# Index copies on VectorE, last span's scatters by choice, paddings on two queues, four banks for turned rows

### What is the reference?

```python
x = x + 0.5 * experts(layernorm(x))
x = x + attn_and_ffn(layernorm(x))
x = x + 0.5 * experts(layernorm(x))

def experts(x, gate_w, W, ...):
    logits = clip(x @ gate_w.T, -50, 50)
    top_w, top_idx = top_k(logits, 2)          # two choices for each token
    rw = softmax(top_w)
    ...                                        # a 512x512 matrix for each of 8 experts
    return sum over the two choices of rw * (x @ matrix[top_idx])
```

### What was edited?

VectorE copies the index of a block out of the loaded rows, three blocks ahead of the block it adds; GpSimd did it ahead of each gather. The last span's scatters go all of the first choice first, then the second's, each with its own semaphore, and the loads of the first choice's blocks wait for the first choice's scatters and paddings alone. The paddings are issued from two queues (SyncE's and ScalarE's), half of the experts each, first choice first. The last span's turned rows go to the four accumulator banks, one each, where they went through one bank in turn; TensorE does all four turns first.

```diff
-    LEAD = 2
+    LEAD, AHEAD = 2, 3
...
+        def pad(eng, k, part):
+            for ke in range(k * E + part, (k + 1) * E, 2):
+                row = eng.snap(eng.value_load(pad_i[0:1, ke:ke + 1], min_val=0, max_val=(2 * E - 1) * REGION + TOK))
+                eng.dma_start(slots[bass.ds(row, P), :], slots[SPARE:SPARE + P, :]).then_inc(pads[k], 16)
...
# SyncE
-                for ke in range(2 * E):
-                    row = sp.snap(sp.value_load(pad_i[0:1, ke:ke + 1], min_val=0, max_val=(2 * E - 1) * REGION + TOK))
-                    sp.dma_start(slots[bass.ds(row, P), :], slots[SPARE:SPARE + P, :]).then_inc(pads, 16)
+                for k in range(2):
+                    pad(sp, k, 0)
...
-                sp.wait_ge(gone_last, 2 * TS * 16)
-                sp.wait_ge(pads, 32 * E)
+                sp.wait_ge(gone_last[0], TS * 16)
+                sp.wait_ge(pads[0], 16 * E)
...
+                    if isinstance(n, int) and n == HALF:
+                        sp.wait_ge(gone_last[1], TS * 16)
+                        sp.wait_ge(pads[1], 16 * E)
...
# GpSimd
-                    for t in range(TS):
-                        for k in range(2):
+                    for k in range(2):
+                        for t in range(TS):
                             pool.indirect_dma_start(slots, ...)
...
                 def gather(n, r, q, k):
-                    pool.wait_ge(xt_in[r], q * 16 + 16)
-                    wait(pool, sent_out[r], q * 16)
-                    pool.sem_inc(ordered, 1)
-                    pool.tensor_copy(idx[r][:], xt[r][:, D + 1:D + 2].bitcast(I32)).then_inc(idx_in, 1)
                     pool.wait_ge(idx_in, n + 1)
...
# ScalarE
-                    act.copy(xT[:, :, n % 2 * P:(n % 2 + 1) * P], ps_T[:]).then_inc(copied, 1)
+                    bank = ps_T[:] if n < NT - TS else last_T[n % TS]
+                    act.copy(xT[:, :, n % 2 * P:(n % 2 + 1) * P], bank).then_inc(copied, 1)
...
+                act.wait_ge(pad_rows, 1)
+                act.wait_ge(spare_s, 16)
+                for k in range(2):
+                    pad(act, k, 1)
...
# VectorE
+                def take_index(n, r, q):
+                    dve.wait_ge(xt_in[r], q * 16 + 16)
+                    wait(dve, sent_out[r], q * 16)
+                    dve.sem_inc(ordered, 1)
+                    dve.tensor_copy(idx[r][:], xt[r][:, D + 1:D + 2].bitcast(I32)).then_inc(idx_in, 1)
+
                 def add(n, r, q, k):
+                    m = n + AHEAD
+                    if not isinstance(n, int) or m < 2 * HALF:
+                        take_index(m, (r + AHEAD) % RING, q + (r + AHEAD) // RING)
                     m = n + 1
                     if not isinstance(n, int) or m < 2 * HALF:
                         take_x_low(m, (r + 1) % RING)
...
+                for n in range(AHEAD):
+                    take_index(n, n, 0)
                 take_x_low(0, 0)
...
# TensorE
+                    final = isinstance(s, int) and s == NSP
...
+                    if final:
+                        pe.wait_ge(added, NSP)
+                    else:
+                        wait(pe, copied, s * TS + t - TS)
...
-                for f in range(3, 10):
-                    route(NSP, 1, f)
+                for t in range(TS):
+                    turn(NSP, 1, t)
+                multiply(NSP, 0)
+                multiply(NSP, 1)
+                turn_back(NSP, 0)
+                turn_back(NSP, 1)
+                count(NSP)
```

More of the change, by code:

```diff
@@ L1551, in feed_forward @@
         idx = [sb(f"idx{r}", [P, 1], I32) for r in range(RING)]
+        last_T = [t[:].rearrange("p (kc n) -> p kc n", kc=KC) for t in acc]
         ps_X = [t[:].rearrange("p (kc n) -> p kc n", kc=KC) for t in (ps_g, ps_u)]
@@ L1559, in feed_forward @@
             sem(n) for n in ("turned", "copied", "multiplied", "taken", "scored", "clipped", "chose", "counted", "placed", "vec"))
-        pads, end, far_s, m_in, spare_s, gone_last, blank, labels, tab_s = (
-            sem(n) for n in ("pads", "end", "far", "m_in", "spare", "gone_last", "blank", "labels", "tab"))
+        end, far_s, m_in, spare_s, blank, tab_s, pad_rows = (
+            sem(n) for n in ("end", "far", "m_in", "spare", "blank", "tab", "pad_rows"))
+        gone_last = [sem(f"gone_last{k}") for k in range(2)]
+        pads = [sem(f"pads{k}") for k in range(2)]
         xt_in = [sem(f"xt_in{r}") for r in range(RING)]
@@ L1642, in _ @@
                         fetch(e)
-                sp.wait_ge(placed, NSP + 1)
+                sp.wait_ge(pad_rows, 1)
                 sp.wait_ge(spare_s, 16)
-                for ke in range(2 * E):
-                    row = sp.snap(sp.value_load(pad_i[0:1, ke:ke + 1], min_val=0, max_val=(2 * E - 1) * REGION + TOK))
-                    sp.dma_start(slots[bass.ds(row, P), :], slots[SPARE:SPARE + P, :]).then_inc(pads, 16)
+                for k in range(2):
+                    pad(sp, k, 0)
                 sp.wait_ge(gone[0], NSP // 2 * 2 * TS * 16)
                 sp.wait_ge(gone[1], (NSP // 2 - 1) * 2 * TS * 16)
-                sp.wait_ge(gone_last, 2 * TS * 16)
-                sp.wait_ge(pads, 32 * E)
                 sp.wait_ge(tab_s, 2)
-                sp.wait_ge(m_in, 16 * E)
+                sp.wait_ge(gone_last[0], TS * 16)
+                sp.wait_ge(pads[0], 16 * E)
                 def load(n, r, q, k):
@@ L1689, in _ @@
                     pool.wait_ge(placed, r + 1)
-                    src, signal = (bt[u], gone[u]) if r < NSP - 1 else (bt[0], gone_last)
-                    for t in range(TS):
-                        for k in range(2):
+                    src = bt[u] if r < NSP - 1 else bt[0]
+                    for k in range(2):
+                        for t in range(TS):
                             pool.indirect_dma_start(slots, bass.IndirectOffsetOnAxis(ap=sent[u][:, k, t:t + 1], axis=0),
-                                                    src[:, t, 1 - k:1 - k + ROW], None).then_inc(signal, 16)
+                                                    src[:, t, 1 - k:1 - k + ROW], None).then_inc(gone[u] if r < NSP - 1 else gone_last[k], 16)
                 pool.wait_ge(x_out[0], 16 * NSP // 2)
                 pool.wait_ge(x_out[1], 16 * NSP // 2)
-                pool.wait_ge(tab_s, 2)
                 def gather(n, r, q, k):
-                    pool.wait_ge(xt_in[r], q * 16 + 16)
-                    wait(pool, sent_out[r], q * 16)
-                    pool.sem_inc(ordered, 1)
-                    pool.tensor_copy(idx[r][:], xt[r][:, D + 1:D + 2].bitcast(I32)).then_inc(idx_in, 1)
                     pool.wait_ge(idx_in, n + 1)
@@ L1940, in _ @@
                 last = counts[:, :, 0]
-                dve.tensor_copy(pad_i[:], last).then_inc(placed, 1)
+                dve.tensor_copy(pad_i[:], last).then_inc(pad_rows, 1)
                 st.chain(dve.tensor_tensor(blocks[:], last, region[:], ALU.subtract))
@@ L1996, in turn @@
                 def turn(s, u, t):
+                    final = isinstance(s, int) and s == NSP
                     wait(pe, normed, s * TS + t - (TS - 1))
-                    wait(pe, copied, s * TS + t - TS)
+                    if final:
+                        pe.wait_ge(added, NSP)
+                    else:
+                        wait(pe, copied, s * TS + t - TS)
                     for kc in range(KC):
-                        op = pe.transpose(ps_T[:, kc, :], rows[1 - u][:, t, kc * P:(kc + 1) * P], cst["ident"][:])
+                        op = pe.transpose((last_T[t] if final else ps_T)[:, kc, :], rows[1 - u][:, t, kc * P:(kc + 1) * P], cst["ident"][:])
                     op.then_inc(turned, 1)
```

### What did one profiled run look like?

The page is one execution under the profiler, slowest core; times in us unless marked ns, Lnnn a source line. Parts: engine busy times, 40 slices in busy tenths (PEclk is TensorE's granted clock), DMA queues, the critical chain, the costliest instruction groups (busy, mean ns, idle before and its releaser), DMA issues. The chain is left out here.

```text
span 2318.6 us, 35173 instructions
## 1 busy us (share of the span) xinstructions
PE 1997.0 (86%) x10969; PEld 1591.8 (69%) x10970; DVE 1055.3 (46%) x2262; ACT 648.1 (28%) x1204; POOL 638.4 (28%) x767
## 2 busy tenths in 40 slices
PE   6514299985999999999959999999999999389997
PEld 4302188864888888888738878777777787267776
DVE  5528622215777777777535323323222232333333
ACT  1204333334444444444334121211211112011111
POOL 0673211112333333333210010101001010256665
PEclk9757599997999999999979999999999999689999
DMA  5465577753222222222143202303021125667675
GB/s 204 93 203 201 181 241 247 246 169 131 77 88 84 85 85 82 81 81 82 42 132 123 91 34 76 110 1 110 14 96 64 47 109 182 227 191 208 182 205 158
DMA packets 168911, 293.49 MB, mean 127 GB/s; under 512 B 26065, under 2 KB 71314, under 8 KB 167852
## 3 DMA queue, kind: packets, MB, share of 16 engines
q1 hardware_dynamic: 131252, 191.38, 25.9%
q0 software_dynamic: 37568, 100.90, 13.4%
HBM read 165.27 MB, written 138.49 MB: 131 GB/s over the span
## 5 line engine op out<-in xcount | busy, mean ns | idle before, releaser
L796 PE MATMUL ff_ps_g<-ff_hh,arena 128*128 128x512 f32 x1056 | 270.2, 405 | 17.3 <-DMA ff_hh<-h2T 11.6
L796 PE MATMUL ff_acc<-arena,ff_aT 128*128 128x512 f32 x1056 | 260.9, 396 | 0.0
L796 PE MATMUL ff_ps_u<-ff_hh,arena 128*128 128x512 f32 x1056 | 260.3, 395 | 0.0
L1918 DVE TENSOR_TENSOR ff_act<-ff_ps_u,ff_sg 128x512 f32<-128x512 f32 x88 | 60.9, 692 | 419.2 <-PE ff_ps_u L796 350.2
L796 PEld LDWEIGHTS ff_ps_g<-ff_hh,arena 128*128 128x128 f32 x1056 | 197.8, 191 | 66.0 <-issue 21.4
L796 PEld LDWEIGHTS ff_acc<-arena,ff_aT 128*128 128x128 f32 x1056 | 198.5, 188 | 48.2
L796 PEld LDWEIGHTS ff_ps_u<-ff_hh,arena 128*128 128x128 f32 x1056 | 197.9, 187 | 48.5
L796 PE MATMUL e_ps_y<-M,e_xT 128*128 x864 | 217.6, 401 | 1.6 <-issue 0.6
L1693 POOL DMA_INDIRECT slots<-ff_bt,ff_sent x64 | 62.1, 970 | 537.3 <-DVE ff_sent L1907 499.7
L796 PEld LDWEIGHTS e_ps_y<-M,e_xT 128*128 128x128 f32 x864 | 158.9, 189 | 34.4 <-issue 3.2
L796 PE MATMUL ff_acc<-arena,ff_hh 128*128 x624 | 159.3, 404 | 7.4 <-issue 5.3
(11 more groups left out here) (358 smaller groups left out, 3317.4 us busy)
## 6 DMA issues: line engine op xcount, KB each, us to landing
ff_hh<-slots SPq DMA_DIRECT2D x78, 257.0 KB, 3.3
e_xt<-dispatched SPq DMA_DIRECT2D x72, 256.0 KB, 2.7
routed<-e_yt SPq DMA_DIRECT2D x72, 256.0 KB, 2.1
m_store<-M POOLq DMA_DIRECT2D x64, 256.0 KB, 2.8
h2T<-at_h2T SPq DMA_DIRECT2D x32, 512.0 KB, 3.5
ff_hh<-h2T SPq DMA_DIRECT2D x8, 2048.0 KB, 10.2
arena<-m_store SPq DMA_DIRECT2D x8, 2048.0 KB, 8.1
table<-sp_zero SPq DMA_DIRECT2D x4, 2048.0 KB, 18.7
```

Source lines behind the costliest of these rows:

```text
L796: m = pe.matmul(out, lhs[a], rhs[b], start=first and n == 0, stop=last and n == 2)
L1918: dve.tensor_tensor(act_f[:], ps_u[:], sg[:], ALU.mult).then_inc(act_s, 1)
```

### How fast was the old version?

| what | value |
|---|---|
| time, median of 3 | 2322.69 us |
| profiled execution: its time / its span | 2320.28 us / 2318.6 us |
| share of the span busy: PE / DVE / ACT / POOL | 86% / 46% / 28% / 28% |
| granted TensorE clock, mean | 0.932 |
| last span: first scatter into the store starts | 2006.52 us |
| last span: TensorE turns the first rows | 1988.61 us |
| last span: first selection step on VectorE | 1999.55 us |
| experts: first matmul of block 0 | 2038.07 us |
| experts: first matmul of block 38 | 2167.17 us |
| experts: first matmul of block 41 / of block 77 | 2180.96 / 2306.22 us |
| load of a block, issue to landing (median) | 3.3 us |
| sum of a block on VectorE, mean of one | 0.75 us |
| scatter of block 38, start on GpSimd / next index copy, which waits for it to land | 2171.85 / 2174.90 us |

### What was expected?

TensorE, at 3.19 us a block, was to become the limit; taking 3.25 us gave 13 us less, and the start, four banks and change of halves 12 us: together 25 us, 2297 us, range 2283 to 2311.

### What happened to the run time?

Run time stayed within half a per cent, down by 0.29%.

The changed kernel took 2316.03 us (median of 8 runs, 2311.23 to 2318.7), the kernel before 2322.26 us beside it (median of 8, 2320.86 to 2324.3): the ratio is 0.9971, with a 95% interval of 0.996 to 0.9982. That is faster by 6 us, where 25 us were forecast. The profiled execution took 2316.05 us, its span is 2314.4 us.

A forecast was written before the change was run, and what follows sets the result against it.

The forecast's parts named there:

- GpSimd set the blocks' pace: Second experts' blocks: GpSimd, at 3.45 us a scatter, would need about 2.67 us without the copy, leaving TensorE the limit.
- The loop over three blocks: VectorE's early index wait: 8.3 us against 9.6 us; strongest way to slower if 12 us, end near 2352 us; slower: 0.08.
- The start: Before the second experts' first block: with paddings on two queues, the first load would land 9 to 12 us earlier.
- Four banks: Last span's turned rows in four accumulator banks: would save about 1.3 us ahead of the scatters.
- Three indices before the first block: Start of the second experts' blocks: VectorE taking three indices first would cost 2 us of the earlier landing.
- The change of halves: Passage from the first choice's blocks to the second's, around block 38: would save about 2 us.

### Why was the prediction right in direction and wrong in size?

The main cause of the outcome: the move of the index copy did free GpSimd, but it put VectorE's wait for a load into another loop, which was as long as GpSimd's work had been, so the blocks, from which 13 us were expected, still came every 3.43 to 3.45 us and gave nothing. The measured gain of 6 us is the earlier start of the first expert block and nothing else. From the last span's first addition to block 0's matmul the kernel before took 58.76 us, the changed one 52.04. With the index copy put back on GpSimd and the other parts kept, the kernel took 2314.91 us and kept the whole gain; with the copy's move alone it took 2323.15 us, against 2321.48 us for the kernel before beside it, and had none. So the direction came out by the start alone; had that part failed too, the time would have stood still.

**GpSimd set the blocks' pace, and the copy's move would free it: right.** In the kernel before, GpSimd's copy, gather and scatter, with the short idle times between them (0.88 us behind its own copy, 0.30 us ahead of the scatter), fill 3.46 us, and that is the distance of two scatters. In the changed kernel GpSimd is all but gone from the chain of work that ends last, and with VectorE copying the index two blocks ahead instead of three, blocks come every 3.19 to 3.21 us.

**The loop over three blocks: named, but mis-sized, and this is the step that failed.** VectorE copies the index of block n+3 before it prepares block n+1, that index waits for its load, and the load waits until the scatter of block n-3 has landed. The prediction put the way from the sum of one block, over its scatter and the load into the freed buffer, to the next matmuls at 8.3 us, against 9.6 us that three blocks take TensorE, and so let it cost a little: 3.25 us a block. The comparison was the right one; the sum was too small. In one round of the changed kernel's trace the way is 10.74 us (from 2278.70 to 2289.44), and over the blocks 44 to 69 10.5 us on the mean. Two terms were too small. The scatter was taken at 2.9 us; in that round it is 4.15 us to landing, and its median in the blocks is 3.8. The hand-overs from one step to the next were given 0.3 us in all; in that round they are 1.4, of which 0.90 us lie between the sum's end and the scatter's start. The load, taken at 3.3 us, was right as a median (3.2 us; 3.69 in that round). With the medians the way is still 9.9 us, an estimate from the same trace. The scatter's size could have been read ahead: it took 3.9 us at the median in the kernel before too. The table ahead of the prediction tells the landing of one scatter only, that of block 38 (3.05 us to the copy that waits for it), at the change of halves.

A loop that is longer than the time it has is the limit: in that round 10.74 us and the block's own matmuls (3.07 us) make 13.8 us for four blocks, 3.45 us a block, with the loop standing just where GpSimd had stood. VectorE waited for loads ahead of its index copies for 39.1 of the 100 us from 2180 to 2280. Two runs show it from two sides. With the index taken two blocks ahead the loop has one block's time more; these waits fell to 5.1 us, and the kernel took 2297.28 us at 3.19 and 3.21 us a block. With the load released by the sum, and the index still three ahead, scatter and load run side by side, and it took 2295.69 us at 3.19 and 3.15 us a block. Both move the same bytes as the changed kernel, at DMA shares from 0.70 to 0.80, so the transfers as such did not forbid the pace.

The Trainium skill, "DMA: Bandwidth & Descriptors", section "Anatomy of one DMA — SWDGE (gpsimd) path", says of a transfer that GpSimd issues that its semaphore fires only when the last byte is confirmed landed, and gives about 2.0 us plus the bytes over 436 GB/s; for the 256 KB of a scatter (128 rows of 512 numbers) that is 2.6 us, an estimate from that page. The trace does not bear that figure out in the loop, where the median scatter took 3.8 us.

**The start: right in kind, twice too large.** 9 to 12 us were expected between the first scatter and the first block's landing, and 5.0 came. Issuing the paddings from two queues and waiting for the first choice's half alone brought the first load's issue 8.8 us closer to the first scatter (17.75 against 26.57 us); its landing then took 6.5 us, not 2.7, because the DMA engines were full with what had been issued ahead of it: their share was 0.92 to 1.08 from 2010 to 2030 us. With all paddings on one queue again, in the kernel with the copy on GpSimd, the engines were at 0.70 when the load went, and it landed in 3.28 us. The prediction had used the full engines, seen in a stretch of four microseconds, to limit what a second queue can save, and did not ask what an earlier load would run into.

**Four banks: 1.3 us expected, 1.7 us seen** in the changed kernel's trace, to the first scatter; with one bank again in the kernel with the copy on GpSimd, the first scatter came 2.2 us later and block 0 only 1.1.

**Three indices before the first block: 2 us expected, none seen.** The first three loads landed within 1.2 us of each other, since they had been held up together. The cost is real where they land apart: 1.8 us with the copy's move alone. **The change of halves: 2 us expected, 0.7 seen.**

### What carries over to other kernels?

When an operation is moved to another engine and made to run ahead there, its wait moves too, and holds up all that stands behind it: here VectorE's copies of 0.15 us waited up to 3.4 us, and the blocks' preparation behind them. In a ring of six buffers, three blocks ahead leaves only three blocks for sum, scatter, load and copy: fetching earlier shortens the time that the refill has. Here two ahead instead of three was worth 18 to 19 us (2297.28 against 2316.03 us; ratios to the kernel before 0.9895 and 0.9971). Before counting on a freed engine's floor, add up the whole loop, with transfer times from the busy stretch and the hand-overs to them, and compare it with the blocks that it spans; and look whether each wait in it must be there, as the load's wait for a landing scatter need not.

An earlier issue is not an earlier landing when the DMA engines are full: of 8.8 us in issue, 5.0 arrived.

### What did the runs show of the hardware that was not expected?

A scatter on GpSimd starts about 0.9 us after the sum that releases it, though GpSimd is idle: 0.90 us for the sum that starts at 2278.70 us in the changed kernel, and 0.91 us at the median of its blocks 44 to 69. A gather of the kernel before shows nearly the same behind GpSimd's own index copy (0.88 us). The same transfer of 257 KB from the store took 2.7 us with quiet queues and 6.5 us behind the paddings.
